# Edge stage of a graph and expert layer: where the low parts of the edge attributes and the cutoff factors are made, and in which order ScalarE works

## The chip, the cores and the metric

The kernel runs on one core of one Trainium2 chip. The engines are named as the profile names them: PE is TensorE, PEld its weight loads, DVE VectorE, ACT ScalarE, POOL GpSimd, SP SyncE. The metric is the device time of one execution in microseconds (us), smaller is better. All times in this section and the following ones are of the kernel before.

## The reference, cut to what matters

A graph layer over 6250 nodes of 256 features and 100,000 edges, sorted by destination, is followed by a mixture of eight experts (two for each node). The graph layer is the part that matters here:

```python
q, k, v = x_norm @ Wq.T + bq, x_norm @ Wk.T + bk, x_norm @ Wv.T + bv
dk = silu(edge_attr @ Wdk.T + bdk)          # edge_attr: 100000 x 64
dv = silu(edge_attr @ Wdv.T + bdv)
attn = sum(q[dst] * k[src] * dk, axis=1)
attn = silu(attn) * cosine_cutoff(edge_weight)
msg = v[src] * dv * attn[:, None]
agg = segment_sum(msg, dst)                 # 6250 x 256
out = agg @ Wo.T + bo
```

## The kernel before, in words

The kernel has stages one after the other: q, k and v of all nodes; the edge stage; the output projection with the routing; the experts. The change touches only the edge stage.

The edge stage works on tiles of 128 edges that lie in one block of 128 destinations. Two tiles are a **pair** p, six pairs a **half** (a half step of the loop), two pairs a **group** g. A half's buffers for pair p (kv_in, ea_in, ea_hi, ea_lo) are used again by pair p of the next half; the buffers of the PSUM results and the small tiles (dkv, onehot, logit, gated, factor) are three deep and go by p mod 3. `before(h, half, p, lag)` names the pair that lies lag pairs back. There are 72 halves, so 432 pairs. Each engine has its own instruction stream, written out by hand and executed in order; a wait on a semaphore (`done`, `group_done`, `wait_ge`) holds all that stands behind it on its engine.

For a pair the work is this:

- SP loads the transposed edge attributes into ea_in and the positions of destinations into rel_in.
- POOL gathers k and v of the two tiles by an indirect DMA into kv_in (L967).
- Products run in a high and a low part. ACT rounds a group's attributes to ea_hi (L987, `round_edges`), POOL subtracts to get ea_lo (L954, `rest_of_edges`, semaphore ea_split).
- PE multiplies the attributes with the weights into dkv (L1046, `products`), ACT takes the silu in place (L1008, `silu`), DVE multiplies kv_in with it (L1108, `products`).
- ACT makes for each group the one-hot matrix of the destinations, in two instructions with tiles stats and onehot_t (L995, L1000, `one_hots_t`). PE gathers q rows with it into the single buffer q_ps (L1061, L1062, `q_rows`).
- DVE multiplies and sums over features to get the logit (L1136, `logits`), ACT takes its silu into gated (L1015, `attention`), DVE multiplies it with the cutoff, which lies in meta_in (L1116, `factors`), and makes a one-hot matrix scaled by the factor (L1126, `one_hots`).
- PE multiplies this matrix with the messages into the single buffer agg_ps (L1072, `sums`), DVE adds that to agg in SBUF (L1149, `add`).

The order on each engine, in iteration p, is as follows. PE: products(p), q_rows(p-1), sums(p-3). DVE: products(p), factors(p-1), add(p-3), one_hots(p-1), logits(p). ACT: round_edges of pairs p and p+1 if p is even, otherwise one_hots_t of p-1 and p; then silu(p-2), attention(p-3). POOL: the two gathers of p and, if p is even, rest_of_edges of p and p+1. The semaphores that matter: PE's products wait for ea_split; its sums(p-3) wait for the add of p-4 and for one_hots(p-3), its q_rows for the logits one pair back; DVE's products(p) wait for the silu of p; attention waits for the logits of its pair.

Of the kernel before, what the change touches and what calls it, by code (L numbers as in the profile page):

```python
# [48 lines left out]
PAIRS = U // 2  # L49
# [6 lines left out]
SUM_LAG = 3  # L56
MAX_CH = -(-(2 * -(-ET // 2) * NT) // CH)
MAX_ITEMS = MAX_CH * CH
MAX_IT = MAX_ITEMS // ITEMS_IT
# [16 lines left out]
F32 = mybir.dt.float32  # L76
# [3 lines left out]
ALU = mybir.AluOpType  # L80
ACT = mybir.ActivationFunctionType
# [62 lines left out]
def build_program(nc, a, out):  # L144

    ctx = ExitStack()
    with ctx:
# [646 lines left out]
        with ExitStack() as s3:  # L794
# [77 lines left out]
            def before(h, half, p, lag):  # L872

                return (h, half, p - lag) if p >= lag else (1 - h, half - 1, p - lag + PAIRS)

            def landed(h, half):

                return 16 if isinstance(half, int) else 8 * (half - h) + 16

            def exists(half):  # L880
                return not (isinstance(half, int) and half < 0)

            def done(eng, sems, at):

                h, half, p = at
                if exists(half):
                    eng.wait_ge(sems[p % 3], 2 * half + p // 3 + 1)

            def group_done(eng, sems, half, g):

                if exists(half):
                    eng.wait_ge(sems[g], half + 1)

            def half_steps(eng, body, drain=None):


                for h in range(2):
                    body(h, h)
                more = eng.value_load(n_run[0:1, 0:1], min_val=1, max_val=MAX_IT - 1)
                with eng.Fori(1, more + 1) as i:  # L900
                    for h in range(2):
                        body(h, 2 * i + h)
                if drain:
                    drain(0, 2 * more + 2)
# [42 lines left out]

            @block.gpsimd
            def _(pool):
                def rest_of_edges(half, g):  # L950
                    group_done(pool, ea_rounded, half, g)
                    pool.sem_inc(gate_pool, 1)
                    two = slice(2 * g, 2 * g + 2)
                    pool.tensor_tensor(ea_lo[:, two, :], ea_in[:, two, :], ea_hi[:, two, :].bitcast(F32),  # L954
                                       ALU.subtract).then_inc(ea_split[g], 1)

                def half_step(h, half):
                    pool.wait_ge(src_landed[h], landed(h, half))
                    pool.sem_inc(gate_pool, 1)
                    for p in range(PAIRS):  # L960
                        if isinstance(half, int) and half == 0 and 2 * p + 1 == U - 3:
                            pool.wait_ge(s_w_parts, 4)
                            pool.sem_inc(gate_pool, 1)
                        done(pool, sum_made, (1 - h, half - 1, p))
                        pool.sem_inc(gate_pool, 1)
                        for u in (2 * p, 2 * p + 1):
                            pool.indirect_dma_start(kv_in[:, u, :], None, kv_table,  # L967
                                                    bass.IndirectOffsetOnAxis(ap=src_i[:, h, u:u + 1], axis=0)) \
                                .then_inc(kv_landed[u], 16)
                        if p % 2 == 0:  # L970
                            rest_of_edges(half, p // 2)

                half_steps(pool, half_step)

            @block.scalar
            def _(act):
                act.wait_ge(s_wd, 80)
                act.activation(w_hi[:, :], w_in, ACT.Copy).then_inc(s_w_hi, 1)
                act.activation(b_hi.bitcast(F32R), b_in, ACT.Copy).then_inc(s_w_hi, 1)

                def round_edges(half, g):
                    for p in (2 * g, 2 * g + 1):
                        act.wait_ge(ea_landed[p], 32 * half + 32)
                        act.sem_inc(gate_act, 1)
                    done(act, dkv_made, (None, half - 1, 2 * g + 1))
                    act.sem_inc(gate_act, 1)
                    act.activation(ea_hi[:, 2 * g:2 * g + 2, :], ea_in[:, 2 * g:2 * g + 2, :], ACT.Copy) \  # L987
                        .then_inc(ea_rounded[g], 1)

                def one_hots_t(half, g):  # L990
                    act.wait_ge(rel_landed[g], 16 * half + 16)
                    act.sem_inc(gate_act, 1)
                    group_done(act, onehot_t_made, *((half - 1, GROUPS - 1) if g == 0 else (half, g - 1)))
                    act.sem_inc(gate_act, 1)
                    act.activation(distance, rel_in[:, g, :], ACT.Abs, bias=neg_part[:, 0:1]).then_inc(turned[g], 1)  # L995
                    done(act, q_made, (None, half - 1, 2 * g + 1))
                    act.sem_inc(gate_act, 1)
                    group_done(act, turned, half, g)
                    act.sem_inc(gate_act, 1)
                    act.activation(onehot_t[:, g, :], distance, ACT.Relu, bias=1.0,  # L1000
                                   scale=-1.0).then_inc(onehot_t_made[g], 1)

                def silu(at):
                    h, half, p = at
                    if exists(half):
                        done(act, dkv_made, at)
                        act.sem_inc(gate_act, 1)
                        act.activation(dkv[:, p % 3, :, :], dkv[:, p % 3, :, :], ACT.Silu).then_inc(dkv_silu[p % 3], 1)  # L1008

                def attention(at):  # L1010
                    h, half, p = at
                    if exists(half):
                        done(act, logit_made, at)
                        act.sem_inc(gate_act, 1)
                        act.activation(gated[:, p % 3, :], logit[:, p % 3, :], ACT.Silu).then_inc(logit_silu[p % 3], 1)  # L1015

                def half_step(h, half):
                    for p in range(PAIRS):
                        if p % 2 == 0:
                            round_edges(half, p // 2)  # L1020
                        else:
                            one_hots_t(half, p // 2)
                        silu(before(h, half, p, 2))
                        attention(before(h, half, p, 3))

                def drain(h, half):
                    for lag in (2, 1, 0):
                        if lag:
                            silu(before(h, half, 0, lag))
                        attention(before(h, half, 0, lag + 1))  # L1030

                half_steps(act, half_step, drain)

# [57 lines left out]
            def _(dve):  # L1091
# [15 lines left out]
                    kv = kv_in[:, 2 * p:2 * p + 2, :]  # L1107
                    dve.tensor_tensor(kv, kv, dkv[:, p % 3, :, :], ALU.mult).then_inc(kv_made[p % 3], 1)  # L1108

                def factors(at):  # L1110
                    h, half, p = at
                    if exists(half):
                        if p == 0:
                            dve.wait_ge(meta_landed[h], landed(h, half))
                        done(dve, logit_silu, at)
                        dve.tensor_tensor(factor[:, p % 3, :], gated[:, p % 3, :], meta_in[:, h, 1, 2 * p:2 * p + 2],  # L1116
                                          ALU.mult).then_inc(factor_made[p % 3], 1)

                def one_hots(at):

# [10 lines left out]
                def logits(h, half, p):  # L1131
                    done(dve, q_made, (h, half, p))
                    done(dve, kv_made, (h, half, p))
                    for k in range(2):
                        kd = kv_in[:, 2 * p + k, 0:D]
                        ins = dve.tensor_tensor_reduce(kd, kd, q_ps[:, k, :], 1.0, 0.0, ALU.mult, ALU.add,  # L1136
                                                       logit[:, p % 3, k:k + 1])
                    ins.then_inc(logit_made[p % 3], 1)
# [10 lines left out]
                        dve.tensor_tensor(agg[:, ds(b * D, D)], agg[:, ds(b * D, D)], agg_ps[:, 0:D],  # L1149
                                          ALU.add).then_inc(added[p % 3], 1)  # L1150

                def half_step(h, half):
                    for p in range(PAIRS):
                        products(h, half, p)
                        factors(before(h, half, p, 1))
                        add(before(h, half, p, SUM_LAG))
                        one_hots(before(h, half, p, 1))
                        logits(h, half, p)

                def drain(h, half):  # L1160
                    factors(before(h, half, 0, 1))
                    one_hots(before(h, half, 0, 1))
                    for lag in range(SUM_LAG, 0, -1):
                        add(before(h, half, 0, lag))

                half_steps(dve, half_step, drain)

        q_room.close()

# [843 lines left out]
```

## Time and profile before

| what | value |
|---|---|
| median of 3 runs (lowest, highest) | 2439.48 us (2437.11, 2441.32) |
| the profiled execution: its time, its span | 2443.43 us, 2441.5 us |
| mean granted PE clock over the span | 0.941 |
| busy share of the span: PE, PEld, DVE, ACT, POOL | 88%, 69%, 78%, 57%, 59% |
| 300 to 1400 us, edge stage only, busy of 1100 us: PE, DVE, ACT, POOL | 1075.9, 1076.9, 774.0, 861.0 us |
| pairs, groups | 432, 216 |

The span is the time from the first to the last instruction. Busy time counts the duration of each instruction; two instructions of an engine that overlap in its pipeline show as two rows whose second starts before the first has ended. A granted clock of 1.00 is TensorE's upper level (2.4 GHz), 0.50 its lower one (1.2 GHz). In a timeline row the first number is the start, the second the duration, both in us from the span's start; a bracket at the end holds the engine's idle time just ahead of the instruction and what ended it.

### The profile page before, as it was taken

Reading aid. Unit: us, or ns where it says so; the run is one execution under the profiler, and the core shown is the slowest. Engines: PE = TensorE matmul, PEld = TensorE weight load, DVE = VectorE, ACT = ScalarE, POOL = GpSimd, SP = SyncE. Lnnn points to the kernel's source line nnn. Section 1 sums busy time; section 2 is a strip of 40 time slices with the busy share of each in tenths; the row PEclk is TensorE's granted clock in tenths of the full one; section 3 lists DMA queues with packets and bytes.
Section 4 is the critical chain, followed back from the end, with each engine's and each line's share of the span. In section 5 each row is a group of like instructions: output and inputs, shape, how many; then the busy total and the mean of one; then the engine's idle time right before and its main releaser. Section 6 shows DMA issues by size and latency. Waiting matters only on the chain. (4 is left out here: it accounts for less than half of the span.)

```text
span 2441.5 us, 61719 instructions
## 1 busy us (share of the span) xinstructions
PE 2147.9 (88%) x13633; PEld 1685.2 (69%) x13634; DVE 1902.4 (78%) x5685; ACT 1400.6 (57%) x2608; POOL 1442.6 (59%) x1484
## 2 busy tenths in 40 slices
PE   2876399999999999999999999687199999999998
PEld 1765266666666666666666666576199999999998
DVE  7665399999999999999999999666256566656654
ACT  0543467677766667767776777366144444544453
POOL 0443377777777777777777877436634344434422
PEclk6988599999999999999999999887599999999999
DMA  3679377787777778788777877554332333232222
GB/s 128 126 116 113 105 220 227 224 230 224 232 226 224 223 225 230 231 224 232 224 231 223 232 228 227 158 178 155 128 75 56 62 77 74 43 77 64 48 45 43
DMA packets 283113, 391.04 MB, mean 160 GB/s; under 512 B 74881, under 2 KB 212625, under 8 KB 282942
## 3 DMA queue, kind: packets, MB, share of 16 engines
q0 software_dynamic: 93120, 267.12, 39.2%
q1 hardware_dynamic: 182894, 117.02, 20.1%
q10 hardware_dynamic: 7056, 6.43, 0.9%
q8 instruction: 14, 0.23, 0.0%
q14 instruction: 29, 0.24, 0.0%
HBM read 333.70 MB, written 57.74 MB: 160 GB/s over the span
## 5 line engine op out<-in xcount | busy, mean ns | idle before, releaser
L967 POOL DMA_INDIRECT kv_in<-kv_table,src_i x864 | 821.7, 951 | 292.6 <-issue 245.5
L1108 DVE TENSOR_TENSOR kv_in<-kv_in,dkv 128x1024 f32<-128x1024 f32 x432 | 525.4, 1216 | 11.8 <-ACT dkv L1008 11.2
L1072 PE MATMUL agg_ps<-kv_in,onehot 128*128 128x256 f32 x1728 | 475.4, 398 | 18.2 <-DVE agg L1149 9.0
L1008 ACT ACTIVATE dkv<-dkv 128x1024 f32<-128x1024 f32 x432 | 435.1, 1007 | 80.7 <-PE dkv L1046 74.3
L1769 POOL DMA_INDIRECT out_x<-weighed,row_i x106 | 164.6, 1553 | 405.7 <-DVEq L1951 375.5
L1072 PEld LDWEIGHTS agg_ps<-kv_in,onehot 128*128 128x128 f32 x1728 | 292.9, 189 | 92.8 <-issue 51.1
L1877 ACT ACTIVATE h_ps<-h_ps,b_cols 128x256 f32<-128x256 f32 x424 | 171.4, 446 | 301.5 <-PE h_ps L1829 301.4
L1136 DVE CUSTOM_DVE_ANT_0 kv_in<-kv_in,q_ps 128x256 f32<-128x256 f32 x864 | 324.8, 412 | 7.8 <-PE q_ps L1062 7.6
L1061 PEld LDWEIGHTS q_ps<-q_hi,onehot_t 128*128 128x128 f32 x864 | 162.4, 188 | 176.4 <-issue 176.4
L1061 PE MATMUL q_ps<-q_hi,onehot_t 128*128 x864 | 268.8, 333 | 16.1 <-issue 11.8
L1126 DVE TENSOR_SCALAR onehot<-iota_free,meta_in,factor 128x128 f32<-128x128 f32 x864 | 264.9, 375 | 0.2
L1842 PE MATMUL y_ps<-w_hi,h_hi 128*128 128x256 f32 x848 | 241.8, 285 | 11.4 <-DVE h_lo L1934 11.4
L1934 DVE TENSOR_TENSOR h_lo<-h_ps,h_hi 128x512 fp32r<-128x512 f32 x212 | 145.2, 690 | 127.1 <-ACT h_hi L1881 121.5
L1842 PE MATMUL y_ps<-w_hi,h_lo 128*128 128x256 f32 x848 | 241.0, 284 | 0.0
L1842 PE MATMUL y_ps<-w_lo,h_hi 128*128 128x256 f32 x848 | 241.0, 284 | 0.0
L1046 PE MATMUL dkv<-w_hi,ea_hi 64*128 64x512 f32 x864 | 217.2, 499 | 24.7 <-POOL ea_lo L954 24.7
L1062 PE MATMUL q_ps<-q_lo,onehot_t 128*128 x864 | 222.2, 279 | 0.0
L1015 ACT ACTIVATE gated<-logit 128x2 f32<-128x2 f32 x432 | 87.9, 204 | 221.6 <-DVE logit L1136 210.8
L1149 DVE TENSOR_TENSOR agg<-agg,agg_ps 128x256 f32 x432 | 180.9, 419 | 23.3 <-issue 7.5
L1046 PEld LDWEIGHTS dkv<-w_hi,ea_hi 64*128 64x128 f32 x864 | 80.9, 184 | 167.5 <-issue 166.1
L1829 PE MATMUL h_ps<-x_hi,w_hi 128*128 128x256 f32 x848 | 174.9, 288 | 5.8 <-DVE x_lo L1910 4.7
L1046 PE MATMUL dkv<-w_lo,ea_hi 64*128 64x512 f32 x864 | 172.2, 394 | 0.0
(292 smaller groups left out, 4672.5 us busy)
## 6 DMA issues: line engine op xcount, KB each, us to landing
rel_in<-rel_rows SPq DMA_DIRECT2D x216, 128.0 KB
ea_in<-in_edge_attr_t SPq DMA_DIRECT2D x864, 32.0 KB
xs<-slot_x SPq DMA_DIRECT2D x55, 272.0 KB
kv_in<-kv_table,src_i POOLq DMA_INDIRECT x864, 3.8
kv_table<-kv_out SPq DMA_DIRECT2D x49, 256.0 KB
w_raw<-in_w POOLq DMA_DIRECT2D x12, 1024.0 KB
agg<-in_x SPq DMA_DIRECT2D x7, 896.0 KB, 10.4
res_table<-agg ACTq DMA_DIRECT2D x49, 128.0 KB, 2.5
```

What stands on the lines that cost most here:

```text
L967: pool.indirect_dma_start(kv_in[:, u, :], None, kv_table, bass.IndirectOffsetOnAxis(ap=src_i[:, h, u:u + 1], axis=0)) \
L1008: act.activation(dkv[:, p % 3, :, :], dkv[:, p % 3, :, :], ACT.Silu).then_inc(dkv_silu[p % 3], 1)
L1046: mm = pe.matmul(dkv[:, p % 3, k, :], x[rows, :], w[rows, :], start=(i == 0), stop=(i == len(terms) - 1))
L1061: pe.matmul(q_ps[:, k, :], hot, q_hi[:, ds(b * D, D)], start=True, stop=False)
L1062: mm = pe.matmul(q_ps[:, k, :], hot, q_lo[:, ds(b * D, D)], start=False, stop=True)
L1072: mm = pe.matmul(agg_ps[:, 0:D], onehot[:, p % 3, k, :], kv_in[:, 2 * p + k, D:2 * D], start=(k == 0), stop=(k == 1))
L1108: dve.tensor_tensor(kv, kv, dkv[:, p % 3, :, :], ALU.mult).then_inc(kv_made[p % 3], 1)
L1126: ins = dve.tensor_scalar(onehot[:, p % 3, k, :], iota_free[:, :], meta_in[:, h, 0, 2 * p + k:2 * p + k + 1], factor[:, p % 3, k:k + 1], A ...
L1136: ins = dve.tensor_tensor_reduce(kd, kd, q_ps[:, k, :], 1.0, 0.0, ALU.mult, ALU.add, logit[:, p % 3, k:k + 1])
L1149: dve.tensor_tensor(agg[:, ds(b * D, D)], agg[:, ds(b * D, D)], agg_ps[:, 0:D], ALU.add).then_inc(added[p % 3], 1)
L1829: mm = pe.matmul(h_ps[:, j, :], w[:, c, j * P:(j + 1) * P], x[:, c, :], start=(i == 0), stop=(i == len(parts) - 1))
L1842: mm = pe.matmul(y_ps[:, k, 0:D], x[:, j, k * P:(k + 1) * P], w[:, j, :], start=(j == 0 and i == 0), stop=(j == KC - 1 and i == 2))
```

## The change

Three things are edited, all in the edge stage. The subtraction that makes ea_lo goes from POOL to DVE: at the end of iteration p, p even, DVE makes the low parts of pairs p+4 and p+5, in the next half where these run over; the first two groups are made ahead of the loop. The product of gated and cutoff goes from DVE (one instruction a pair) to ACT (one Copy with a scale for each of the pair's two tiles), behind a wait for gated itself. ACT's order in iteration p becomes attention(p-4), silu(p-2), then round_edges or one_hots_t. DVE's loop is written out so that the last iteration makes no attributes of a half that doesn't exist.

```diff
             @block.gpsimd
-                def rest_of_edges(half, g):
-                    group_done(pool, ea_rounded, half, g)
-                    pool.sem_inc(gate_pool, 1)
-                    two = slice(2 * g, 2 * g + 2)
-                    pool.tensor_tensor(ea_lo[:, two, :], ea_in[:, two, :], ea_hi[:, two, :].bitcast(F32),
-                                       ALU.subtract).then_inc(ea_split[g], 1)
...
-                        if p % 2 == 0:
-                            rest_of_edges(half, p // 2)
...
             @block.scalar   # attention(at)
+                        if p == 0:
+                            act.wait_ge(meta_landed[h], landed(h, half))
+                            act.sem_inc(gate_act, 1)
                         act.activation(gated[:, p % 3, :], logit[:, p % 3, :], ACT.Silu).then_inc(logit_silu[p % 3], 1)
+                        done(act, logit_silu, at)
+                        act.sem_inc(gate_act, 1)
+                        done(act, onehot_made, before(h, half, p, 3))
+                        act.sem_inc(gate_act, 1)
+                        for k in range(2):
+                            ins = act.activation(factor[:, p % 3, k:k + 1], gated[:, p % 3, k:k + 1], ACT.Copy,
+                                                 scale=meta_in[:, h, 1, 2 * p + k:2 * p + k + 1])
+                        ins.then_inc(factor_made[p % 3], 1)
                 def half_step(h, half):
                     for p in range(PAIRS):
+                        attention(before(h, half, p, 4))
+                        silu(before(h, half, p, 2))
                         if p % 2 == 0:
                             round_edges(half, p // 2)
                         else:
                             one_hots_t(half, p // 2)
-                        silu(before(h, half, p, 2))
-                        attention(before(h, half, p, 3))
...
             @block.vector
-                def factors(at):
...
-                        dve.tensor_tensor(factor[:, p % 3, :], gated[:, p % 3, :], meta_in[:, h, 1, 2 * p:2 * p + 2],
-                                          ALU.mult).then_inc(factor_made[p % 3], 1)
+                def rest_of_edges(half, g):
+                    group_done(dve, ea_rounded, half, g)
+                    two = slice(2 * g, 2 * g + 2)
+                    dve.tensor_tensor(ea_lo[:, two, :], ea_in[:, two, :], ea_hi[:, two, :].bitcast(F32),
+                                      ALU.subtract).then_inc(ea_split[g], 1)
...
-                def half_step(h, half):
-                    for p in range(PAIRS):
+                AHEAD = 4
+
+                def steps(h, half, pairs, following):
+                    for p in pairs:
                         products(h, half, p)
-                        factors(before(h, half, p, 1))
                         add(before(h, half, p, SUM_LAG))
                         one_hots(before(h, half, p, 1))
                         logits(h, half, p)
+                        if p % 2 == 0:
+                            if p + AHEAD < PAIRS:
+                                rest_of_edges(half, (p + AHEAD) // 2)
+                            elif following:
+                                rest_of_edges(half + 1, (p + AHEAD - PAIRS) // 2)
+
+                early, late = range(PAIRS - AHEAD), range(PAIRS - AHEAD, PAIRS)
+                for g in range(AHEAD // 2):
+                    rest_of_edges(0, g)
...
```

## Rows read from the trace of the kernel before

**Rows 1.** Busy time by engine, edge stage: stretch, length, PE, PEld, DVE, ACT, POOL, PEclk

```profile
300.00:1400.00 1100.00, 1075.90 (x6054) 712.50 (x6054) 1076.88 (x3406) 774.01 (x1324) 861.00 (x947) 1.00 0.79 226
```

**Rows 2.** Timeline of DVE: product of the first and of the last pair, of 432

```profile
286.83 1.22 DVE L1108 TENSOR_TENSOR kv_in<-kv_in,dkv 128x1024 f32<-128x1024 f32 x1 [10.53 <-ACT dkv L1008]
...
1541.99 1.22 DVE L1108 TENSOR_TENSOR kv_in<-kv_in,dkv 128x1024 f32<-128x1024 f32 x1
```

**Rows 3.** Timeline of DVE: one pair in the steady part

```profile
1003.66 0.09 DVE L1136 DVE_READ_ACCUMULATOR2_ANT logit<- 128x1 f32 x1
1003.75 1.22 DVE L1108 TENSOR_TENSOR kv_in<-kv_in,dkv 128x1024 f32<-128x1024 f32 x1
1004.89 0.15 DVE L1116 TENSOR_TENSOR factor<-gated,meta_in 128x2 f32<-128x2 f32 x1
1004.96 0.41 DVE L1149 TENSOR_TENSOR agg<-agg,agg_ps 128x256 f32 x1
1005.29 0.59 DVE L1126 TENSOR_SCALAR onehot<-iota_free,meta_in,factor 128x128 f32<-128x128 f32 x2
...
1006.14 0.41 DVE L1136 CUSTOM_DVE_ANT_0 kv_in<-kv_in,q_ps 128x256 f32<-128x256 f32 x1
...
1006.49 1.22 DVE L1108 TENSOR_TENSOR kv_in<-kv_in,dkv 128x1024 f32<-128x1024 f32 x1
```

**Rows 4.** Timeline of ACT over the same stretch

```profile
1001.33 0.72 ACT L995 ACTIVATE stats<-rel_in,neg_part 128x512 bf16<-128x512 bf16 x1
1002.17 0.63 ACT L1000 ACTIVATE onehot_t<-stats 128x512 fp32r<-128x512 bf16 x1
1002.71 1.00 ACT L1008 ACTIVATE dkv<-dkv 128x1024 f32<-128x1024 f32 x1
1003.87 0.21 ACT L1015 ACTIVATE gated<-logit 128x2 f32<-128x2 f32 x1 [0.15 <-DVE logit L1136]
1004.16 0.42 ACT L987 ACTIVATE ea_hi<-ea_in 128x256 fp32r<-128x256 f32 x1
1005.06 1.01 ACT L1008 ACTIVATE dkv<-dkv 128x1024 f32<-128x1024 f32 x1 [0.48 <-PE dkv L1046]
```

**Rows 5.** Timeline of PE, one pair, clock at 1.00

```profile
1003.73 0.50 PE L1046 MATMUL dkv<-w_hi,ea_hi 64*128 64x512 f32 x2
...
1004.53 0.40 PE L1046 MATMUL dkv<-b_parts,ones_r 64*128 64x512 f32 x2
...
1005.52 1.10 PE L1072 MATMUL agg_ps<-kv_in,onehot 128*128 128x256 f32 x4
1006.55 0.50 PE L1046 MATMUL dkv<-w_hi,ea_hi 64*128 64x512 f32 x2
```

**Rows 6.** Timeline of PE, the same products soon after the stage's start

```profile
294.86 0.79 PE L1046 MATMUL dkv<-w_hi,ea_hi 64*128 64x512 f32 x2
...
296.31 0.63 PE L1046 MATMUL dkv<-b_parts,ones_r 64*128 64x512 f32 x2
```

**Rows 7.** Busy time by engine: four stretches ahead of the stage, one of rows 6

```profile
121.80:126.60 4.80, 2.54 (x14) 2.09 (x14) 2.18 (x7) 2.75 (x5) 0.29 (x1) 1.00 1.16 60
130.70:136.40 5.70, 5.70 (x18) 4.86 (x19) 2.46 (x6) 0.97 (x3) 3.88 (x6) 0.50 0.25 78
150.50:153.70 3.20, 0.00 (x0) 0.00 (x0) 2.73 (x16) 1.42 (x3) 1.12 (x2) 1.00 0.64 181
153.70:157.00 3.30, 2.83 (x7) 2.29 (x8) 1.58 (x4) 0.00 (x0) 2.47 (x3) 0.50 0.27 98
294.80:296.90 2.10, 2.10 (x10) 1.19 (x9) 2.10 (x7) 1.05 (x3) 1.57 (x2) 0.50 0.40 118
```

**Rows 8.** Timeline of POOL: a group's attributes, and the gather a period before and right behind

```profile
1002.00 0.96 POOL L967 DMA_INDIRECT kv_in<-kv_table,src_i  x1 [0.16 <-issue]
...
1006.83 0.75 POOL L954 TENSOR_TENSOR ea_lo<-ea_in,ea_hi 128x256 fp32r<-128x256 f32 x1
1007.73 0.96 POOL L967 DMA_INDIRECT kv_in<-kv_table,src_i  x1 [0.16 <-issue]
```

More of the change, by code:

```diff
@@ L1022, in half_step @@
                             one_hots_t(half, p // 2)
-                        silu(before(h, half, p, 2))
-                        attention(before(h, half, p, 3))
                 def drain(h, half):
[L1027 to L1030, printed above, removed]
+                    for lag in (4, 3, 2, 1):
+                        attention(before(h, half, 0, lag))
+                        if lag > 2:
+                            silu(before(h, half, 0, lag - 2))
                 half_steps(act, half_step, drain)
@@ L1108, in products @@
                     dve.tensor_tensor(kv, kv, dkv[:, p % 3, :, :], ALU.mult).then_inc(kv_made[p % 3], 1)
-                def factors(at):
[L1111 to L1115, printed above, removed]
-                        dve.tensor_tensor(factor[:, p % 3, :], gated[:, p % 3, :], meta_in[:, h, 1, 2 * p:2 * p + 2],
-                                          ALU.mult).then_inc(factor_made[p % 3], 1)
+                def rest_of_edges(half, g):
[3 more added lines that the diff above has]
+                                      ALU.subtract).then_inc(ea_split[g], 1)
                 def one_hots(at):
@@ L1158, in half_step @@
                         logits(h, half, p)
[L1160 to L1166, printed above, removed]
+                        if p % 2 == 0:
[6 more added lines that the diff above has]
+                    rest_of_edges(0, g)
+                steps(0, 0, early, True)
+                steps(0, 0, late, True)
+                steps(1, 1, early, True)
+                more = dve.value_load(n_run[0:1, 0:1], min_val=1, max_val=MAX_IT - 1)
+                with dve.Fori(0, more) as i:
+                    steps(1, 2 * i + 1, late, True)
+                    steps(0, 2 * i + 2, early, True)
+                    steps(0, 2 * i + 2, late, True)
+                    steps(1, 2 * i + 3, early, True)
+                end = 2 * more + 2
+                steps(1, 2 * more + 1, late, False)
+                one_hots(before(0, end, 0, 1))
+                for lag in range(SUM_LAG, 0, -1):
+                    add(before(0, end, 0, lag))
         q_room.close()
```

## The prediction

> **What bounds the kernel now.** I read the busy shares of the edge stage first, then the distance between products on DVE, then the timelines of DVE, ACT and PE over one pair, and last the code for who waits for whom. The shares show two engines full: PE is busy 1075.9 and DVE 1076.9 of 1100 us, at a PE clock of 1.00, while ACT has 326 us free and POOL 239 [rows 1]. The first product of DVE starts at 286.83 us and the last, 431 pairs later, at 1541.99 [rows 2]: 2.912 us a pair, or 5.82 us for two pairs. Two pairs are the period of the attributes' work, so I count in such periods. The rest of the span, some 1180 us of other stages, is not touched.
>
> DVE's instructions follow each other without a hole: product to factor 1.14 us, factor to add 0.07, add to one-hot 0.33, one period in all 1006.49 - 1003.75 = 2.74 [rows 3]. PE's take 1006.55 - 1003.73 = 2.82 [rows 5]. So both run close to 2.8 us a pair, in step, with hardly any slack between them: DVE's add frees the one buffer that PE's next sums need, and PE's products feed, through ACT's silu, DVE's next product. What matters for this change is therefore not an engine's load but whether a new wait on DVE closes a loop through ACT.
>
> **The change, part by part.**
>
> *Work moved.* DVE loses the factor. It was hidden behind the product's tail but for 0.07 us start to start [rows 3], so a pair on DVE takes 2.74 - 0.07 = 2.67. DVE gains one subtraction of 128x256 for each group. The trace has none on DVE; nearest is the add, of the same 256 elements a partition: 0.33 to the next start, 0.41 busy [rows 3]. Below that nothing is likely; above it lies POOL's own 0.75 [rows 8]. I take 0.33. By load alone a period on DVE would be 2 x 2.67 + 0.33 = 5.67, no more than now.
>
> ACT gains two Copies of one column for each pair, each with a scale read from a tile. The small silu takes 0.21, and a row with a bias read from a tile (stats) takes 0.72 against 0.63 for one without (onehot_t, same 512 elements) [rows 4]; so I estimate 0.21 + 0.09 = 0.30 a Copy. Below, 0.21; above, 0.42, the next larger instruction (ea_hi). Between dependent instructions of ACT lie 1002.17 - 1001.33 - 0.72 = 0.12, and independent ones overlap by 1002.17 + 0.63 - 1002.71 = 0.09 [rows 4]. From the start of gated to the earliest start of the next silu that is 0.21 + 0.12 + 0.30 + 0.30 - 2 x 0.09 = 0.75. A hand-over between engines takes 0.12 (logit read out at 1003.75, gated at 1003.87 [rows 3, 4]; the last product matmul ends at 1004.93, silu at 1005.06 [rows 4, 5]).
>
> POOL loses 0.75 us a period. It now needs 1007.73 - 1002.00 = 5.73 of the 5.82 us [rows 8], so it isn't what ends last; faster, it only waits longer for a free slot of kv_in. SP's loads wait for ea_split of the half before, which comes earlier than now. I cost both at nothing; the cover is the POOL's distance from its slots, and if that is gone a gather may be late by one, 0.95 us, rarely.
>
> *The new loop.* DVE, at the end of an even iteration p, wants ea_hi of pair p+4. ACT rounds it in its iteration p+4, and that begins with attention(p), which waits for logits(p), the instruction just ahead on DVE; then comes silu(p+2), then the rounding. So the four pairs ahead on DVE are no distance at all: each even iteration DVE stands from its own logits until ACT has done attention, a silu and the rounding. Queued behind it on DVE are product, add, one-hots and logits of p+1; PE waits for that add before its sums(p-1), and the products of p+3 stand behind the sums. Let ea_hi of p+4 end at 0:
>
> - DVE starts ea_lo at 0.12, the product of p+1 at 0.45, its add at 0.45 + 1.14 = 1.59 (done 2.00), its logits are done 0.45 + 2.73 = 3.18 (6.14 + 0.41 - 3.75 - 0.07 = 2.73 [rows 3]); product of p+2 at 0.45 + 2.67 = 3.12, logits of p+2 done at 5.85.
> - PE starts sums(p-1) at 2.12, products of p+3 1.03 later at 3.15 (1006.55 - 1005.52), done 1.20 later at 4.35 (1004.93 - 1003.73); the next sums start 1.79 after 3.15, the products of p+4 at 5.97, done 7.17 [rows 5].
> - ACT could start attention(p+1) at 3.30 and be ready at 4.05, but silu(p+3) needs its products: 4.47. It ends at 5.48; then stats at 5.39 (overlap), onehot_t 0.84 later at 6.23, and ACT is free at 6.77 (0.54 on) [rows 4]. attention(p+2), whose logits were there at 5.85, starts only then: its silu at 7.52 (products of p+4: 7.29), done 8.53, the rounding 8.44 to 8.86.
>
> So a period is 8.86 us at full clock, against 5.82: no engine is full, the loop sets the time. In it PE works without a break from 2.12 to 5.97 + 1.79 = 7.76 and then stands until 8.86 + 2.12 = 10.98: 3.2 us idle each period, where now it has none.
>
> *The clock.* In the stage ahead, PE stood 3.20 us from 150.50; in the 3.30 us behind that the clock was 0.50. A burst at 130.70 ran 5.70 us at 0.50, while a hole of 2.26 us inside 121.80 to 126.60 left it at 1.00 [rows 7]. So I expect that most of these idle stretches bring the clock down for 3.3 us or more. At 0.50 (294.80 to 296.90, [rows 7]) the products take 296.31 + 0.63 - 294.86 = 2.08 [rows 6] in place of 1.20, a ratio of 1.73. If 3.3 us run so, PE is late by 3.3 x (1 - 1/1.73) = 1.4 us; what lies ahead of silu(p+3) (4.35 - 2.12 = 2.23 at full clock) can lose at most 1.63. That delay moves the whole chain behind silu(p+3). I take 1.4, between 0 and 1.63: a period of 10.26. A fall of 5.7 us would make PE late by 2.4 and silu(p+4) start at 7.29 + 2.4 = 9.69: a period of 11.03.
>
> *The sum.* There are 216 groups, of which the first two are made ahead: 214 periods x (10.26 - 5.82) = 950 us. The profiled execution took 2443.4 (span 2441.5 and 1.9 around it), 4 above the median of the runs: 2439.5 + 950, about 3390 us. Without the clock it is 214 x 3.04 = 651, or 3090.
>
> **The rivals.**
>
> *Clock stays at 1.00.* The idle stretch of 2.26 us speaks for it, the one of 3.20 against it. 3090 us.
>
> *The bare loop.* If one_hots_t finds a place elsewhere and never stands ahead of attention(p+2), that starts at 5.97, and a period is 5.97 + 0.75 + 1.01 - 0.09 + 0.42 = 8.06: 2440 + 214 x 2.24 = 2920. Against it: ACT's order is fixed.
>
> *Clock at 0.50 throughout.* All of PE's path to the products of p+4 takes 1.73 x (7.17 - 2.12) = 8.74, silu(p+4) starts at 10.98, a period is 12.3: 3830. Against it: PE was at 0.50 still at 294.80 [rows 7], at the start of this stage, and with work at hand at 1.00 from 300 on [rows 1].
>
> *Faster: the rounding is there in time.* The mechanism would be that ACT has ea_hi of p+4 ready before DVE has logits(p), so that the wait costs nothing. Then DVE needs 5.67 a period and PE 2 x 2.82: at best 216 x (5.82 - 5.67) = 32 us less, 2407. It decides where the rounding ends earlier than the logits; ACT's order puts attention(p) ahead of it, so I see no way but a misreading of the order. The Trainium skill (GPSIMD Engine Reference, section Engine selection) has elementwise work on two inputs belong on VectorE, GpSimd being about half as fast; POOL's 0.75 against DVE's 0.41 agrees, and by this rule the move is a gain of this kind.
>
> *Occupancy alone.* If loads set the time, DVE's busy time changes by +0.41 - 2 x 0.15 = +0.11 a period, 24 us: 2463. The Trainium skill (Perfetto Trace Analysis, section Identifying the Most-Contended Engine) takes the engine with the highest occupancy as the one that sets the time, and by it 2463 would be the answer. Rows 3 and 5 show no engine with slack to take a wait of 3 us, so I give it little.
>
> **How the numbers follow.** Part of each period at half clock (3220 to 3640 for a PE delay of 0.7 us to somewhat more than a 5.7 us fall): 0.58. Full clock: 0.20. Bare loop: 0.07. Half clock throughout: 0.09. Occupancy: 0.03. Faster: 0.03. The likeliest gives 3390. The range reaches down to the full clock with 0.15 us a period for the Copies and hand-overs, 3060, and up to 3640; outside lie the bare loop, the half clock and the last two, some 0.2. A measurement of this kernel can tell about 0.2% (5 us) from no change. Faster holds 0.03, same 0.01, slower 0.96.
>
> **What would show it.** Right: in the edge stage an idle time of 2 us or more on DVE ahead of the new subtraction, released by ACT's ea_hi, 214 times; DVE and PE busy about 60% of the stage; the product-to-product distance on DVE alternating between about 2.7 and about 7.6; ACT waiting for dkv; a granted clock well under 1.00 in the stage; the subtraction near 0.41; stages ahead and behind unchanged. Wrong on the clock: 1.00 through the stage, and a period near 8.9. Wrong on the loop: ea_lo on DVE without idle time before it, a period near 5.8; I would then have misread which iteration of ACT rounds which group.

## The result and the profile after

| kernel | median us (lowest to highest) | ratio, 95% interval |
|---|---|---|
| before | 2439.16 (2437.11 to 2441.32, 4 runs) | 1 |
| after | 3393.6 (3390.93 to 3394.65, 4 runs) | 1.3911 [1.3887, 1.3935] |

The change costs 954 us. In the profiled executions, whose spans differ by 948 us, 944 of them lie in the edge stage. The first and the last product of DVE after the change, which answer to [rows 2]:

```profile
288.55 1.21 DVE L1110 TENSOR_TENSOR kv_in<-kv_in,dkv 128x1024 f32<-128x1024 f32 x1
...
2488.08 1.22 DVE L1110 TENSOR_TENSOR kv_in<-kv_in,dkv 128x1024 f32<-128x1024 f32 x1
```

That is 2199.5 us for 431 pairs where it was 1255.2, so the 944 us; the stage begins 1.7 us later, and what follows the last product takes 3389.2 - 2488.1 = 901.1 us against 899.5. Two pairs take 10.21 us on average instead of 5.82.

The busy times in the stage (columns as in [rows 1]) and the waits of DVE, ACT and PE there (engine, line, who ended the wait: us in total, times, longest):

```profile
300.00:2300.00 2000.00, 1380.91 (x6260) 908.93 (x6260) 1147.09 (x3322) 936.96 (x2155) 738.67 (x782) 0.83 0.46 129
```

```profile
DVE ea_lo L1115 <- ACT ea_hi L978: 616.9, 195, 3.8
DVE kv_in L1135 <- PE q_ps L1064: 230.9, 152, 2.1
...
ACT gated L1009 <- DVE logit L1135: 631.5, 195, 3.5
ACT dkv L999 <- PE dkv L1048: 322.1, 239, 2.1
...
PE agg_ps L1074 <- DVE agg L1148: 617.5, 195, 3.4
```

The engines wait for each other in a ring. 195 times in 2000 us, once for each group, DVE waits for the rounding, 616.9 / 195 = 3.16 us. ACT waits as often for DVE's logits, PE as often for DVE's add, 3.17 us. DVE and PE, 98% busy before, are busy 57% and 69%. PE's granted clock was 1.00 in the stage and is 0.83.

One period of ACT and DVE in which the clock stayed at 1.00, from one rounding to the next (timeline as in [rows 3, 4]):

```profile
1000.27 0.41 ACT L978 ACTIVATE ea_hi<-ea_in 128x256 fp32r<-128x256 f32 x1
1003.92 0.20 ACT L1009 ACTIVATE gated<-logit 128x2 f32<-128x2 f32 x1 [3.24 <-DVE logit L1135]
1004.33 0.48 ACT L1015 ACTIVATE factor<-gated,meta_in 128x1 f32<-128x1 f32 x2 [0.21 <-ACT gated L1009]
1005.11 1.01 ACT L999 ACTIVATE dkv<-dkv 128x1024 f32<-128x1024 f32 x1 [0.30 <-PE dkv L1048]
1006.03 0.71 ACT L986 ACTIVATE stats<-rel_in,neg_part 128x512 bf16<-128x512 bf16 x1
1006.87 0.63 ACT L991 ACTIVATE onehot_t<-stats 128x512 fp32r<-128x512 bf16 x1
1007.40 0.18 ACT L1009 ACTIVATE gated<-logit 128x2 f32<-128x2 f32 x1
1007.88 0.48 ACT L1015 ACTIVATE factor<-gated,meta_in 128x1 f32<-128x1 f32 x2 [0.29 <-ACT gated L1009]
1008.26 1.00 ACT L999 ACTIVATE dkv<-dkv 128x1024 f32<-128x1024 f32 x1
1009.21 0.39 ACT L978 ACTIVATE ea_hi<-ea_in 128x256 fp32r<-128x256 f32 x1
```

```profile
1000.71 0.42 DVE L1115 TENSOR_TENSOR ea_lo<-ea_in,ea_hi 128x256 fp32r<-128x256 f32 x1 [3.36 <-ACT ea_hi L978]
1001.06 1.21 DVE L1110 TENSOR_TENSOR kv_in<-kv_in,dkv 128x1024 f32<-128x1024 f32 x1
1002.19 0.41 DVE L1148 TENSOR_TENSOR agg<-agg,agg_ps 128x256 f32 x1
...
1003.71 1.22 DVE L1110 TENSOR_TENSOR kv_in<-kv_in,dkv 128x1024 f32<-128x1024 f32 x1
```

The rounding ends at 1000.68, the next one at 1009.60: 8.92 us. In between ACT goes through attention (waiting 3.24 us for the logits), silu (waiting 0.30 for PE), the one-hot matrix, attention, silu, rounding, and the second attention starts as soon as the one-hot matrix lets it.

The next period is a slow one. The stretches of it (columns as in [rows 7]), PE's sums of the period above, and PE's sums and first products of this one:

```profile
1008.40:1011.60 3.20, 0.00 (x0) 0.00 (x0) 1.97 (x4) 1.20 (x2) 0.95 (x1) 0.98 0.83 263
1011.66:1014.60 2.94, 2.94 (x8) 1.99 (x10) 2.92 (x10) 0.68 (x3) 0.08 (x1) 0.50 0.12 28
1014.70:1018.60 3.90, 3.90 (x26) 2.62 (x22) 0.87 (x5) 2.74 (x6) 2.46 (x3) 0.98 0.47 127
```

```profile
1002.75 1.10 PE L1074 MATMUL agg_ps<-kv_in,onehot 128*128 128x256 f32 x4 [2.85 <-DVE agg L1148]
...
1011.66 2.05 PE L1074 MATMUL agg_ps<-kv_in,onehot 128*128 128x256 f32 x4 [3.36 <-DVE agg L1148]
1013.64 0.79 PE L1048 MATMUL dkv<-w_hi,ea_hi 64*128 64x512 f32 x2
```

PE stands 3.36 us, works 2.9 us at 0.50 and then at 1.00 again. Its sums take 1.98 us to the next product where they took 1.03 [rows 5]. Counted from all product starts of the stage, 49 periods are fast (8.84 us on average), 120 are like this one (10.32) and 46 are longer (11.41); in one of the long ones the clock is at 0.50 from 1042.3 to 1049.0.

Which sort a period is goes with how long PE stood ahead of it. From the eighth period to the last but one, PE stood 2.76 to 2.86 us ahead of each of the 47 fast ones, as at 1002.75, and its sums behind that took 1.03 to 1.07 us to the next product. Ahead of each of the other 160 it stood 3.18 to 3.37 us, and the sums took 1.97 to 2.01. Every long period is followed by a fast one.

### The profile page after: what moved, and what is told of

The parts are those of the page before. It is cut to its first block and busy times, and to the rows that moved or that the text cites. A ratio compares the mean times of both kernels' runs of the same rounds, so it can differ in the third digit from the quotient of the medians.

```text
span 3389.2 us, 62980 instructions
## 1 busy us (share of the span) xinstructions
PE 2444.1 (72%) x13633; PEld 1872.9 (55%) x13634; DVE 1942.1 (57%) x5469; ACT 1550.2 (46%) x3472; POOL 1275.4 (38%) x1268
## 5 line engine op out<-in xcount | busy, mean ns | idle before, releaser
L1074 PE MATMUL agg_ps<-kv_in,onehot 128*128 128x256 f32 x1728 | 651.7, 516 | 677.9 <-DVE agg L1148 677.9
L1074 PEld LDWEIGHTS agg_ps<-kv_in,onehot 128*128 128x128 f32 x1728 | 401.7, 257 | 766.8 <-issue 603.9
L1115 DVE TENSOR_TENSOR ea_lo<-ea_in,ea_hi 128x256 fp32r<-128x256 f32 x216 | 92.0, 426 | 686.7 <-ACT ea_hi L978 686.7
L1063 PE MATMUL q_ps<-q_hi,onehot_t 128*128 x864 | 288.9, 354 | 7.9 <-DMA blocks_in<-item_tab 5.0
L1048 PE MATMUL dkv<-w_hi,ea_hi 64*128 64x512 f32 x864 | 265.8, 612 | 23.5 <-DVE ea_lo L1115 23.5
L1063 PEld LDWEIGHTS q_ps<-q_hi,onehot_t 128*128 128x128 f32 x864 | 175.5, 203 | 182.1 <-issue 182.1
L1015 ACT ACTIVATE factor<-gated,meta_in 128x1 f32<-128x1 f32 x864 | 207.4, 287 | 93.2 <-ACT gated L1009 93.2
L1064 PE MATMUL q_ps<-q_lo,onehot_t 128*128 x864 | 239.5, 297 | 0.0
L1048 PEld LDWEIGHTS dkv<-w_hi,ea_hi 64*128 64x128 f32 x864 | 97.6, 223 | 226.3 <-issue 226.3
L1048 PE MATMUL dkv<-w_hi,ea_lo 64*128 64x512 f32 x864 | 210.5, 484 | 0.0
```

The lines of the kernel that those rows point to most:

```text
L1015: ins = act.activation(factor[:, p % 3, k:k + 1], gated[:, p % 3, k:k + 1], ACT.Copy, scale=meta_in[:, h, 1, 2 * p + k:2 * p + k + 1])
L1048: mm = pe.matmul(dkv[:, p % 3, k, :], x[rows, :], w[rows, :], start=(i == 0), stop=(i == len(terms) - 1))
L1063: pe.matmul(q_ps[:, k, :], hot, q_hi[:, ds(b * D, D)], start=True, stop=False)
L1064: mm = pe.matmul(q_ps[:, k, :], hot, q_lo[:, ds(b * D, D)], start=False, stop=True)
L1074: mm = pe.matmul(agg_ps[:, 0:D], onehot[:, p % 3, k, :], kv_in[:, 2 * p + k, D:2 * D], start=(k == 0), stop=(k == 1))
```

## The experiments

Each was compared with runs of the kernel before on the same chip; ratios are to those. "a period" is two pairs, on average between the first and the last product start of the profiled execution; it was 5.82 before and is 10.21 after the change. pool_lo, ahead2, ahead3, split_hot and between lie within 2% of the kernel before.

| run | median us | ratio, 95% interval | a period |
|---|---|---|---|
| pool_lo | 2426.1 | 0.9977 [0.9958, 0.9996] | 5.79 |
| round_early | 2542.0 | 1.0463 [1.0428, 1.0498] | 6.24 |
| ahead2 | 2436.2 | 1.0014 [0.9998, 1.003] | 5.82 |
| filler | 3085.1 | 1.2685 [1.2629, 1.274] | 8.84 |
| ahead3 | 2428.2 | 0.9973 [0.9964, 0.9983] | 5.78 |
| old_order | 2872.7 | 1.1795 [1.1766, 1.1823] | 7.81 |
| lo_only | 2684.2 | 1.1021 [1.1, 1.1041] | 6.97 |
| ahead3_old | 2505.0 | 1.0279 [1.0261, 1.0296] | 6.12 |
| split_hot | 2462.0 | 1.0119 [1.0102, 1.0136] | 5.95 |
| factor_back | 3307.6 | 1.3597 [1.357, 1.3624] | 9.84 |
| between | 2431.1 | 0.9958 [0.9944, 0.9973] | 5.77 |

### Is it the loop, or the work that was moved?

**pool_lo** undoes the first part of the change only. (This and the later diffs are cut to the lines that matter, against the changed kernel.)

```diff
             @block.gpsimd
...
+                        if p % 2 == 0:
+                            rest_of_edges(half, p // 2)      # on POOL, as before
...
             @block.vector
...
-                        if p % 2 == 0:
-                            if p + AHEAD < PAIRS:
-                                rest_of_edges(half, (p + AHEAD) // 2)
-                            elif following:
-                                rest_of_edges(half + 1, (p + AHEAD - PAIRS) // 2)
```

> The changed kernel with the subtraction back on POOL; the factor stays on ACT and ACT keeps its new order. Loop theory (DVE's wait for the rounding is the cost): no engine waits for a rounding that stands behind its own logits, so the time is near that of before, 2400 to 2500 us, a period (two pairs) 5.7 to 6.0 us. Rival (the factor's Copies and ACT's new order are the cost, since one_hots on DVE waits for them): near 3390 us.

2426 us, even 0.2% less than before. The factor on ACT and ACT's new order cost nothing by themselves; all of the loss needs the subtraction on DVE.

**ahead2** changes one number.

```diff
-                AHEAD = 4
+                AHEAD = 2
```

> The changed kernel with one number changed: the subtraction on DVE is two pairs ahead in place of four, for which ACT has long rounded. Loop theory: the wait for the rounding is gone; PE's products of p+2 now start only when DVE has ended iteration p, which by the rows of before leaves silu just in time: 5.7 to 6.2 us a period, 2400 to 2530 us. Rival (farther ahead is always safer, so nearer is worse): over 3390 us.

2436 us. The subtraction is on DVE, the same instructions run, and the loss is gone: the distance makes it, in the opposite sense to what "ahead" suggests. PE waits a little for the subtraction instead:

```profile
PE dkv L1048 <- DVE ea_lo L1115: 66.5, 189, 0.4
```

189 times 0.35 us in 1100 us; on the whole it is no different from before.

**round_early** keeps four pairs ahead and lets ACT round earlier.

```diff
+                ROUND_AHEAD = 2
...
                         attention(before(h, half, p, 4))
                         silu(before(h, half, p, 2))
-                        if p % 2 == 0:
-                            round_edges(half, p // 2)
-                        else:
+                        if p % 2:
                             one_hots_t(half, p // 2)
+                        elif p + ROUND_AHEAD < PAIRS:
+                            round_edges(half, (p + ROUND_AHEAD) // 2)
+                        elif following:
+                            round_edges(half + 1, (p + ROUND_AHEAD - PAIRS) // 2)
...
```

> The changed kernel, the subtraction on DVE four pairs ahead as in it, but ACT rounds a group two pairs earlier, so that the rounding of pair p+4 stands in ACT's iteration p+2, ahead of attention of p. Loop theory: DVE's idle time ahead of the subtraction falls from 3.2 us to nearly nothing, the period to 5.7 to 6.0 us, the time to 2400 to 2500 us, the clock back to 1.00 in the stage. Rival (the subtraction on DVE costs by its load or its place, whatever the rounding's time): well over 2500 us, DVE still idle ahead of it.

DVE's wait ahead of the subtraction is gone, as expected, but the expectation missed: 2542 us is above its 2500. ACT now waits for the attributes, DVE for ACT's factor, and SP for ACT:

```profile
ACT ea_hi L978 <- DMA ea_in<-in_edge_attr_t: 105.5, 58, 3.5
...
DVE onehot L1142 <- ACT factor L1015: 75.7, 81, 2.9
...
SPq L927 <- ACT stats L986: 93.6, 58, 2.8
```

58 times in 1100 us the attributes had not landed. SP issues a group's loads one behind the other, about 4.7 us for each group in this trace (four loads take 3.05 to 3.25 us to issue), and so early a rounding overtakes it about once a half, by 1.8 us. 89 of the 215 periods are 5.7 us, the others longer. SP itself waits as often, 1.6 us each, for ACT's stats before it may load new positions, and the next attributes stand behind that load in its queue. The loop went and a new wait came; that SP's queue is the cause is read from the trace and was not tried.

### How long is the loop?

**old_order** and **lo_only** shorten it: the first takes silu out of it, by ACT's order of before; the second leaves the factor on DVE, too.

```diff
 # old_order: the changed kernel, ACT
-                        attention(before(h, half, p, 4))
-                        silu(before(h, half, p, 2))
                         if p % 2 == 0:
                             round_edges(half, p // 2)
                         else:
                             one_hots_t(half, p // 2)
+                        silu(before(h, half, p, 2))
+                        attention(before(h, half, p, 3))
 # lo_only: the same, and the factor back
-                        for k in range(2):
-                            ins = act.activation(factor[:, p % 3, k:k + 1], ..., ACT.Copy, scale=...)
+                        factors(before(h, half, p, 1))       # DVE, behind products
```

> The changed kernel, four pairs ahead, with ACT's order of the kernel before (round or one-hots, silu, attention). The rounding of p+4 now stands right behind attention of p, without the silu in between: the loop is shorter, not gone. Loop theory: by the rows of before a period of 7.5 us at full clock, 2800 us, up to 2950 with falls of the clock; DVE still idle ahead of the subtraction. Rival (ACT's new order alone made the loop): near 2440 us. Rival (the loop doesn't matter, only the subtraction's place): 3390 us.

> The kernel before with one part of the change: the subtraction on DVE four pairs ahead; the factor stays on DVE and ACT keeps its old order. The loop is attention of p (one small silu) and the rounding alone. Loop theory: by the rows of before 6.7 us a period, 2600 to 2700 us, with little loss of clock since PE stands about 1 us a period. Rival (the loss comes with the factor's Copies): near 2440 us.

2873 and 2684 us: both within what was expected, and no rival near. With old_order, 124 of the 215 periods are 7.5 us, as worked out for full clock. DVE's wait in 1100 us shrinks with the loop, with old_order first and lo_only second:

```profile
DVE ea_lo L1115 <- ACT ea_hi L978: 242.8, 140, 2.2
```

```profile
DVE ea_lo L1113 <- ACT ea_hi L978: 150.1, 157, 1.7
```

That is 1.73 us each and 0.96 us each, against 3.16 after the change.

**factor_back** leaves the loop as changed and takes only the Copies away.

```diff
 # the changed kernel; ACT:
-                            ins = act.activation(factor[:, p % 3, k:k + 1], ..., ACT.Copy, scale=...)
 # DVE:
+                        factors(before(h, half, p, 1))
```

> The changed kernel, four pairs ahead and ACT's new order, with the factor back on DVE, so without the Copies on ACT. Loop theory: attention is shorter, but silu of p+4 then waits for PE's products, so the period falls only from 8.86 to 8.70 us at full clock; with the same falls of the clock some 10.0 us and 3300 to 3390 us. Rival (the Copies on ACT are a main part of the loss): under 3000 us.

3308 us: the Copies are some 80 of 954 us (1.3911 - 1.3597 of 2439). They weigh little: attention is shorter, but silu of p+4 then waits for PE's products, as it does not in the period shown of the changed kernel (1008.26).

```profile
1008.83 1.01 ACT L999 ACTIVATE dkv<-dkv 128x1024 f32<-128x1024 f32 x1 [0.18 <-PE dkv L1037]
```

### What is the clock's part?

**filler** gives PE something to do while it stands.

```diff
                         q_rows(before(h, half, p, Q_LAG))
+                        if p % 2 == 0:
+                            done(pe, kv_made, before(h, half, p, 2))
+                            for _ in range(12):
+                                pe.matmul(dkv[:, (p + 1) % 3, 0, :], ones_r[:, :], w_hi[:, :], start=True, stop=True)
                         sums(before(h, half, p, SUM_LAG))
```

> The changed kernel with twelve extra matmuls of 128x512 on PE in each stretch in which it stands idle (they write a PSUM buffer that the next products write anew, so the result is the same). They fit in the 3.2 us of idle time. Theory that the lower clock is 1.4 us of each period: the granted clock stays at 1.00, the period falls from 10.26 to about 8.9 us, the time to some 3100 us, though PE does more work. Rival (the period of 10.3 is due to hand-overs or ACT, not to the clock): 3390 us or more.

```profile
300.00:1400.00 1100.00, 1040.32 (x5475) 724.88 (x5474) 714.59 (x2118) 593.25 (x1369) 470.21 (x498) 1.00 0.53 149
```

The clock stays at 1.00, and with 2592 matmuls more (12 for each of 216 groups) the kernel is faster by 1.3911 - 1.2685 of 2439 us, some 300 us: 1.4 us a period. The period itself is 8.84 us where it was 10.21. That part of the loss is the clock's; the rest, some 655 us, is the loop at full clock.

### Other places for the subtraction

**ahead3** makes the subtraction at the end of odd iterations, three pairs ahead; **ahead3_old** does so with ACT's order of before.

```diff
-                AHEAD = 4
+                AHEAD = 3
-                        if p % 2 == 0:
+                        if p % 2 == 1:
                             if p + AHEAD < PAIRS:
                                 rest_of_edges(half, (p + AHEAD) // 2)
```

> The changed kernel with the subtraction three pairs ahead in place of four: DVE makes pairs p+3 and p+4 at the end of each odd iteration p. The rounding of p+3 stands behind attention of p-1 on ACT, one iteration earlier than DVE's own logits of p. Loop theory: DVE hardly waits ahead of the subtraction, PE (unlike with two pairs ahead) doesn't wait for it either, the period comes near DVE's own 5.67 us, the time to 2400 to 2430 us, below the kernel before. Rival (any subtraction far ahead on DVE closes the loop): over 2800 us.

> Three pairs ahead as in the run of that name, with ACT's order of the kernel before. Loop theory: no rounding behind DVE's own logits here either, so near the kernel before or a little faster, 2390 to 2450 us; attention comes right behind silu and waits there for the logits, so that one-hots and rounding stand ahead of the next silu and not ahead of attention. If the factor's lateness costs more than that, this one is the faster of the two, otherwise the slower.

ahead3 takes 2428 us, 0.27% less than before. Its period, 5.78, is 0.11 above DVE's own work. The place, in DVE's and ACT's timeline of it:

```profile
1003.81 0.42 DVE L1148 TENSOR_TENSOR agg<-agg,agg_ps 128x256 f32 x1
1004.26 0.60 DVE L1125 TENSOR_SCALAR onehot<-iota_free,meta_in,factor 128x128 f32<-128x128 f32 x2
```

```profile
1003.75 0.48 ACT L1015 ACTIVATE factor<-gated,meta_in 128x1 f32<-128x1 f32 x2 [0.29 <-ACT gated L1009]
```

The one-hots start 0.45 us behind the add, not 0.33, when the factor ends at 1004.23. This is one of the later places: on average over the stage such lateness is 0.05 us a period, half of the 0.11. Much of the rest is the rounding again, which ends just as DVE could start to subtract (1005.08 + 0.40 = 1005.48); in 212 of 216 groups the subtraction starts within 0.04 us of its end.

```profile
1005.08 0.40 ACT L978 ACTIVATE ea_hi<-ea_in 128x256 fp32r<-128x256 f32 x1
...
1005.50 0.42 DVE L1115 TENSOR_TENSOR ea_lo<-ea_in,ea_hi 128x256 fp32r<-128x256 f32 x1
```

ahead3_old missed its expectation, 2505 us: there DVE waits for silu, 179 times 0.36 us in 1100 us.

```profile
DVE kv_in L1110 <- ACT dkv L999: 64.7, 179, 0.6
```

**split_hot** was to free the factor by splitting ACT's one-hot pair, on top of ahead3.

```diff
                         attention(before(h, half, p, 4))
+                        if p % 2 == 0:
+                            one_hots_t(...)             # second instruction, of the group of p-1
                         silu(before(h, half, p, 2))
                         if p % 2 == 0:
                             round_edges(half, p // 2)
                         else:
-                            one_hots_t(half, p // 2)
+                            distances(half, p // 2)     # first instruction alone
```

> Three pairs ahead, as in ahead3, and ACT's two instructions for the one-hot matrix no longer stand together: the first stays in the odd iteration, the second goes into the next even one, behind attention and ahead of silu. In ahead3 each even iteration's one_hots on DVE starts 0.12 us late, when the factor comes, because ACT ends the one-hot matrix first. Theory: that wait goes, the period falls from 5.78 to DVE's own 5.67 us, the time by 214 x 0.11 = 24 us to some 2405 us. Rival (PE and DVE in step cost what is left, whatever ACT does): as ahead3, 2425 to 2430 us.

It missed, both ways: 2462 us, slower than ahead3. The wait for the factor is gone (every one-hot starts 0.33 or 0.34 us behind its add), but it was worth 0.05 us a period and not the 0.12 of the expectation. The silu and the rounding moved back behind the second one-hot instruction, and DVE waits ahead of its subtraction, as after the change:

```profile
DVE ea_lo L1123 <- ACT ea_hi L978: 27.8, 126, 0.3
```

**between** leaves ACT alone and moves the subtraction within DVE's iteration.

```diff
-                AHEAD = 4
+                AHEAD = 2
...
                         add(before(h, half, p, SUM_LAG))
-                        one_hots(before(h, half, p, 1))
-                        logits(h, half, p)
                         if p % 2 == 0:
                             if p + AHEAD < PAIRS:
                                 rest_of_edges(half, (p + AHEAD) // 2)
                             elif following:
                                 rest_of_edges(half + 1, (p + AHEAD - PAIRS) // 2)
+                        one_hots(before(h, half, p, 1))
+                        logits(h, half, p)
```

> The changed kernel with the subtraction two pairs ahead and, in each even iteration, between DVE's add and its one_hots in place of behind the logits. The rounding of p+2 is long done then (ACT made it in front of attention of p-1, or right behind), PE gets ea_lo 1.2 us earlier than with two pairs ahead at the end, and the subtraction fills the 0.12 us in which ahead3's one_hots waited for the factor. Theory: no engine waits for the attributes, the period is DVE's own 5.67 us, some 2405 us. Rival (PE and DVE in step cost what is left): 2425 to 2435 us, as ahead2 and ahead3.

```profile
1002.62 0.41 DVE L1148 TENSOR_TENSOR agg<-agg,agg_ps 128x256 f32 x1
1002.96 0.42 DVE L1115 TENSOR_TENSOR ea_lo<-ea_in,ea_hi 128x256 fp32r<-128x256 f32 x1
1003.29 0.60 DVE L1125 TENSOR_SCALAR onehot<-iota_free,meta_in,factor 128x128 f32<-128x128 f32 x2
1003.80 0.41 DVE L1135 CUSTOM_DVE_ANT_0 kv_in<-kv_in,q_ps 128x256 f32<-128x256 f32 x1
...
1005.62 0.41 DVE L1148 TENSOR_TENSOR agg<-agg,agg_ps 128x256 f32 x1
1006.00 0.60 DVE L1125 TENSOR_SCALAR onehot<-iota_free,meta_in,factor 128x128 f32<-128x128 f32 x2
```

```profile
1005.49 0.48 ACT L1015 ACTIVATE factor<-gated,meta_in 128x1 f32<-128x1 f32 x2 [0.21 <-ACT gated L1009]
```

2431 us with a ratio of 0.9958 [0.9944, 0.9973] to the kernel before on its chip (2440.7 there), 0.4% less: the lowest ratio of all, though its interval overlaps those of ahead3 and pool_lo. 145 of 215 periods are 5.7 us, as DVE's work alone; the mean of all is 5.77, so the expected 2405 was not reached, and the time fits its rival. No instruction of DVE waits for the rounding in its trace. Most of what is left comes from the factor: in odd iterations it ends late (1005.49 + 0.48 = 1005.97), and the one-hots start only then, 0.38 us behind the add in place of 0.33. Over the stage this comes to 0.07 us a period, of the 0.10 above DVE's own 5.67.

## Why the prediction was right, and what it missed

The forecast was 3390 us, with a range of 3060 to 3640; 3393.6 was measured.

- **What bounds the kernel.** DVE and PE in step without slack, 5.82 us a period. The period grew by 4.39 us, and DVE stands (616.9 + 230.9) / 195 = 4.35 us of it, so there was no slack to take the wait. The same work placed without the loop (ahead2, between) takes no longer than before. So a wait decided here, not the load. By the rule of the Trainium skill on the highest occupancy (Perfetto Trace Analysis, section Identifying the Most-Contended Engine) the estimate from the rows was 2463 us, and the measurement does not bear it out.
- **The new loop.** Predicted 8.86 us a period at full clock; 8.92 in the timeline above, 8.84 for the mean of 49 fast periods, 8.84 with filler. Its stations came out within 0.1 us: counted from the rounding's end, product of p+1 at 0.38 (0.45), sums at 2.07 (2.12), silu of p+3 at 4.43 (4.47), attention of p+2 at 6.72 (6.77), silu of p+4 at 7.58 (7.52). The waits on DVE, PE and ACT, 3.2 us each and once a group, are where they were put. One reading does not carry what it says: POOL's 5.73 us [rows 8] is from start to start and holds idle time, as POOL was busy 861.0 of 1100 us, 4.56 a period. After the change POOL mostly waits for PE's sums to free a slot (347 times, 1117 us in 2000), so the term cost nothing, as put.
- **The costs.** Subtraction on DVE 0.426 us on average, 0.35 to the next start (0.33 to 0.41 were used); a Copy 0.287 (0.30). The gap between dependent small instructions on ACT was mis-sized: 0.21 to 0.29, not 0.12. So attention takes 0.86 to the next silu in place of 0.75 (1007.40 to 1008.26); earlier hand-overs, 0.03 instead of 0.12 from ACT to DVE, gave that back.
- **The clock.** 1.4 us a period was taken, 1.4 measured by filler. That PE loses its clock by standing was right; that the size came out was in part luck. There are three sorts of period, not one: full clock in 49 of 215 (8.84), a fall of about 3 us in 120 (10.32 against 10.26), a longer one in 46 (11.41 against 11.03 for the long fall). Their losses of 0, 1.5 and 2.6 us happen to average to the 1.4 that was taken for every period, and the 1.63 called the most that could be lost was passed in 46. The long fall was put too short, 5.7 us where PE worked from 1042.53 to 1049.0, and the ratio 1.73, taken from the products, was used for all of PE's work, though the sums lose more, 1.98 against 1.03.

  One row was also misread. The stretch of 3.20 us from 150.50 [rows 7] ends before PE starts again; PE stood 3.67 us:

```profile
154.16 0.77 PE L771 MATMUL proj<-wqkv_hi,turned_hi 128*128 128x512 f32 x1 [3.67 <-DVE turned_lo L606]
```

  So nothing that was read showed what a stand between 2.3 and 3.7 us does, and the 3.2 us expected for this loop lie between them. In this kernel the clock fell behind the stands of 3.18 to 3.37 us and stayed at 1.00 behind those of 2.76 to 2.86; that the forecast put 3.2 on the right side was luck. The Trainium skill (TensorE: Matmul & The Clock Gate, section Loop structure matters more than you think) shows a loop with a long wait for DMA ahead of every matmul as one in which TensorE runs cold. This trace agrees for its shorter waits, for DVE and once a period: the granted clock is 0.83 in the stage with them and 1.00 with filler.
- **What was not foreseen.** In the slow periods DVE waits for q before its logits, 152 times, 231 us in 2000. It costs the loop nothing in this trace: the one-hot matrix stands ahead of the attention that needs those logits, and ACT waits for logits 195 times there, once a group, each time ahead of the first attention.
- **The rivals.** The full clock is what filler ran at, and its time was 3085 (3090 predicted). The bare loop, the clock at 0.50 throughout, the rounding in time and occupancy alone didn't come.

## What to carry to other kernels

A distance of n iterations on one engine is a distance only if the producer's engine reaches that item without waiting for what the consumer has just done. Follow the item through every in-order queue: find in which iteration the producer makes it, and what stands ahead of it there. Here the lags of ACT (4) and of DVE's look-ahead (4) cancelled, and two or three pairs ahead were better than four.

When such a loop makes PE stand in every period, its clock can be a second price on top: here it was a third of the loss.

## What the runs showed of the hardware that was not expected

- PE's fp32 sums (four matmuls of 128x256) take 1.03 us to the next product at a clock of 1.00 and 1.98 at 0.50, nearly twice, while the products take 1.20 and 2.08.
- A small Copy on ACT that reads its scale from a tile takes 0.287 us (864 instructions), and starts 0.21 us or more behind the instruction that it depends on, where the larger pair (stats, onehot_t) shows 0.12.
- Stands of PE that differ by 0.3 us went with different clocks in 207 periods of the changed kernel: 1.00 behind 2.76 to 2.86 us, 0.50 behind 3.18 to 3.37 us.
